# One row block of every second chunk of a graph layer's gathers, fetched row by row from two other queues

## The chip, the cores and the metric

The kernel runs on one core of one Trainium2 chip (trn2). The metric is device time in microseconds (us) of one execution, the median over several.

## What is computed

Two graph convolutions over 6250 nodes with 96 features and 200000 edges that are sorted by their destination. A message is the product of the source node's row with a weight matrix plus the product of the edge's 32 attributes with another; each node takes the maximum over its incoming edges. The reference, cut to what matters:

```python
def _egnn_conv(x, src, dst, edge_attr, W_msg, W_edge, W_root, b):
    msg = x[src] @ W_msg + edge_attr @ W_edge
    agg = jax.ops.segment_max(msg, dst, num_segments=x.shape[0])
    agg = jnp.where(jnp.isneginf(agg), 0.0, agg)
    return agg + x @ W_root + b
...
h = jnp.maximum(_layernorm(x, axis=-1), 0.0)
c1 = jax.nn.leaky_relu(_egnn_conv(h, src, dst, edge_attr, W1_msg, W1_edge, W1_root, b1))
c2 = jax.nn.leaky_relu(_egnn_conv(c1, src, dst, edge_attr, W2_msg, W2_edge, W2_root, b2))
return x + c2
```

## The kernel before

**Stages.** Per layer there is a node stage (the products y = h @ W_msg and the root term for all 49 tiles of 128 nodes), an edge stage, and a gather of the aggregates back to the nodes. y is stored in HBM as `y_table` (6272 rows of 96 fp32) and is also kept in SBUF as three bf16 parts (`y_parts`). The edge stage takes most of the time.

**Edge stage.** The edges, padded to 200704, are laid out as 128 partitions by 1568 steps, so that each partition holds a contiguous run. A chunk is 28 steps, that is 7 groups of 4; there are 56 chunks a layer. Two chunks make a round, the even one (half 0) and the odd one (half 1), each with its own half of `ring`, which holds one 128x96 block of messages per step. All engines run through the 28 rounds in step by semaphores; the loops are written in `rounds`.

**Where the rows of y come from.** Of the 28 blocks of a chunk, 24 are fetched by POOL: one indirect DMA each (`gather_round`, L478), 128 rows of `y_table` by the indices in a column of `meta_sb`. The other four, the "hot" blocks, step 3 of groups 0, 2, 4 and 6 (`HOT`), are made without a gather. DVE builds a one-hot matrix `wide` (`build_onehot`, L808) from the row numbers, and PE multiplies it with `y_parts` in 49 matmuls per block (L1078), on top of the block's edge product (L1074). ACT copies the result from PSUM into `hot_parts` (L687, named `y_and_h` in the trace), and DVE adds its three parts into the ring (`hot_message`, L886). ACT also turns the row numbers of a later chunk into bf16 (`place_hot`, L609), and DVE moves them into PSUM (`move_hot_ids`, L802).

**What DVE does in a chunk.** `same` and `cut` (L846, L849) mark where a run of equal destinations goes on. For each group `own_messages` (L879) adds the gathered rows and PE's edge product (L1065), and four `scan_step`s (L904) carry the running maximum from one step to the next: a strict chain of 1568 steps a layer. A group's own message is issued within the scan of the group before it, after its third step, and the one-hot for the next chunk after the scan of a group that has a hot block.

**Who waits for whom.** `own_messages` waits for the gathers of its group and for PE. `hot_message` waits for ACT's copy. PE's edge product of a group waits until the message that used its PSUM bank four, five or nine groups earlier is done, and its hot block waits for the copy of the hot block two before (two banks) and for its one-hot. ACT's copy waits for the hot message four before (four buffers). POOL's gathers of a chunk wait for the store of the same half one round before (`maxima_stored`), for the indices and for the first group of the chunk before. SP stores a chunk's maxima in two pieces (L376, after 20 and after 28 steps), and loads `meta_sb` (L354), `ea` (L356) and `hot_sb` (L350) two chunks ahead.

```python
own = GROUP * D if g not in HOT else HOT[g] * D
dve.wait_ge(gathered[slot], 16 * (GROUP - (g in HOT)) * (m + 1))
dve.wait_ge(edge_ready, CHUNK_GROUPS * (2 * m + half) + g + 1)
```

## Time and profile before

| | |
|---|---|
| median of 3 runs | 3617.9 us (3614.67 to 3618.93) |
| the profiled execution | 3629.85 us, of which span 3628.0 us |
| busy share of the span | PE 92%, DVE 85%, POOL 75%, PE's weight loads 73%, ACT 10% |
| mean granted clock of TensorE | 0.967 of full |
| indirect DMAs for the edges (L478) | 2688, 2 x 56 x 24 |
| hot blocks | 448, 2 x 56 x 4, of 49 matmuls each |
| traffic | 402 MB, 111 GB/s |

Durations in the rows are those of single instructions. Those of neighbours on one engine overlap, so the cost of an instruction in a row of them is the distance from its start to the start of the next. What ends an engine's idle time stands in brackets; "issue" there means that nothing which the profile shows was waited for. POOL's rows show only the busy part of a gather. SP's DMA instructions are rows of "SPq"; they take time on SP's queue, while the data moves later.

### The profile page before, as it was taken

To read this page: it belongs to the slowest core of one execution; us is meant where nothing else is said; L and a number is where in the kernel's file an instruction comes from. 1 tells how busy PE (TensorE), PEld (TensorE's weight loads), DVE (VectorE), ACT (ScalarE), POOL (GpSimd) and SP (SyncE) were. 2 spreads that over 40 slices of the span, in tenths; PEclk is the share of its full clock that TensorE was granted. 3 is DMA by queue.
4 is the path that set the end of the run, shared out by engine and by line. 5 is a ranking of instruction groups with operands and counts; after the bars stand their busy time and mean duration, and the time that the engine had idled before them with its cause. 6 is when DMAs were issued, how large, how long until landed. Compare 5 with 4: busy or idle time off the path is not lost. (4 is left out here: it accounts for less than half of the span.)

```text
span 3628.0 us, 69057 instructions
## 1 busy us (share of the span) xinstructions
PE 3350.9 (92%) x24911; PEld 2631.3 (73%) x24911; DVE 3093.1 (85%) x5372; ACT 361.7 (10%) x803; POOL 2716.4 (75%) x2866
## 2 busy tenths in 40 slices
PE   6999999999999999999599999999999999999980
PEld 5777777777777777777477777777777777777760
DVE  7998888888888888888668888888888888888882
ACT  7200000000000000000220000000000000000000
POOL 7777777777777777777767777777777777777775
PEclk7999999999999999999679999999999999999995
DMA  6333333333333333333323333333333333333333
GB/s 196 104 117 110 109 109 110 110 109 109 110 109 109 109 110 109 109 110 109 112 76 110 110 109 109 109 110 109 109 109 110 109 109 110 110 109 109 110 109 103
DMA packets 181539, 402.15 MB, mean 111 GB/s; under 512 B 70406, under 2 KB 76230, under 8 KB 181254
## 3 DMA queue, kind: packets, MB, share of 16 engines
q1 hardware_dynamic: 89030, 253.01, 18.4%
q0 software_dynamic: 92480, 148.78, 17.8%
q8 instruction: 14, 0.23, 0.0%
q14 instruction: 15, 0.12, 0.0%
HBM read 240.11 MB, written 161.46 MB: 111 GB/s over the span
## 5 line engine op out<-in xcount | busy, mean ns | idle before, releaser
L478 POOL DMA_INDIRECT ring<-y_table,meta_sb x2688 | 2553.4, 950 | 835.1 <-issue 816.9
L1078 PE MATMUL psum<-y_parts,search_space 128*128 128x288 bf16 x21952 | 2765.0, 286 | 7.7 <-DVE search_space L808 7.7
L1078 PEld LDWEIGHTS psum<-y_parts,search_space 128*128 128x128 bf16 x21952 | 2155.4, 99 | 528.4 <-DVE search_space L808 7.9
L808 DVE TENSOR_TENSOR search_space<-psum,tile_no 128x6272 bf16<-128x6272 bf16 x448 | 1530.7, 3417 | 4.9 <-ACT tile_no L700 4.8
L904 DVE SCALAR_TENSOR_TENSOR ring<-ring,cut 128x96 f32<-128x96 f32 x3135 | 991.0, 316 | 61.8
L879 DVE TENSOR_TENSOR ring<-ring,psum 128x288 f32<-128x288 f32 (+1 forms) x784 | 387.8, 495 | 339.0 <-DMA ring<-y_table,meta_sb 278.4
L1065 PE MATMUL psum<-w_edge_sb,ea 128*128 128x288 f32 (+1 forms) x1568 | 537.4, 450 | 97.1 <-DVE ring L879 94.2
L687 ACT COPY y_and_h<-psum 128x288 f32<-128x288 f32 x448 | 178.7, 399 | 3071.9 <-PE psum L1078 3059.3
L1065 PEld LDWEIGHTS psum<-w_edge_sb,ea 128*128 128x128 f32 x1568 | 259.5, 190 | 241.9 <-DVE ring L879 166.1
L886 DVE TENSOR_REDUCE ring<-y_and_h 128x96 f32<-128x288 f32 x448 | 213.6, 477 | 4.4 <-ACT y_and_h L687 4.3
L1074 PEld LDWEIGHTS psum<-w_edge_sb,ea 128*128 128x128 f32 x896 | 170.7, 191 | 48.4 <-ACT y_and_h L687 1.0
L1074 PE MATMUL psum<-w_edge_sb,ea 128*128 128x96 f32 x896 | 160.7, 261 | 0.6 <-ACT y_and_h L687 0.6
L541 POOL DMA_INDIRECT agg<-maxima,agg_row x98 | 99.6, 1016 | 34.2 <-issue 30.1
L609 ACT ACTIVATE hot_tile<-hot_sb,minus_base 128x512 bf16<-128x512 int32 x113 | 81.7, 723 | 1.4 <-DMA y_table<-y_and_h 1.0
L943 DVE TENSOR_TENSOR agg<-agg,root_sb 128x480 f32<-128x480 f32 (+1 forms) x22 | 13.4, 608 | 78.7 <-DMA agg<-maxima,agg_row 78.7
L1018 PE MATMUL psum<-w_node_sb,hT 96*128 96x96 f32 (+1 forms) x392 | 78.6, 392 | 1.2 <-ACT hT L620 1.2
L1018 PEld LDWEIGHTS psum<-w_node_sb,hT 96*128 96x128 f32 (+1 forms) x392 | 77.7, 306 | 2.2 <-ACT hT L620 2.1
L455 POOL DMA_INDIRECT search_space<-dst_rows,row_i x40 | 42.8, 1070 | 12.1 <-issue 10.7
L802 DVE COPY psum<-hot_tile 128x256 int32<-128x256 int32 x112 | 46.8, 418 | 0.7 <-ACT hot_tile L609 0.7
L1008 PE MATMUL psum<-ident,y_and_h 128*96 128x128 f32 x49 | 13.0, 426 | 30.1 <-DVE y_and_h L948 30.1
L1008 PE MATMUL psum<-ident,ring 128*96 128x128 f32 x49 | 9.9, 372 | 27.5 <-DVE ring L763 24.4
L1008 PEld LDWEIGHTS psum<-ident,y_and_h 128*96 128x96 f32 x49 | 8.3, 192 | 32.5 <-issue 20.0
(87 smaller groups left out, 304.0 us busy)
## 6 DMA issues: line engine op xcount, KB each, us to landing
maxima<-ring SPq DMA_DIRECT2D x112, 960.0 KB, 3.8
ea<-ea_t SPq DMA_DIRECT2D x114, 448.0 KB
ring<-y_table,meta_sb POOLq DMA_INDIRECT x2688, 2.4
maxima<-ring SPq DMA_DIRECT2D x112, 384.0 KB, 2.3
hot_sb<-hot_src SPq DMA_DIRECT2D x114, 256.0 KB
y_table<-y_and_h SPq DMA_DIRECT2D x18, 240.0 KB, 2.6
meta_sb<-meta SPq DMA_DIRECT2D x114, 28.5 KB
rest<-x_rows SPq DMA_DIRECT2D x9, 240.0 KB, 3.5
```

Source lines behind the costliest of these rows:

```text
L478: pool.indirect_dma_start(out=ring_step(slot, j), out_offset=None, in_=y_table[:, :], in_offset=bass.IndirectOffsetOnAxis(ap=meta_sb[:, ha ...
L541: pool.indirect_dma_start(out=agg[:, half, k * D:(k + 1) * D], out_offset=None, in_=maxima[:, :], in_offset=bass.IndirectOffsetOnAxis(ap=a ...
L609: nc.scalar.activation(hot_tile[:, half, :], hot_sb[:, half, :], ACT.Identity, bias=minus_base[:, 0:1]).then_inc(hot_tile_ready, 1)
L687: nc.scalar.copy(hot_parts[:, q, :], hot_bank(half, q)).then_inc(hot_copied, 1)
L808: nc.vector.tensor_tensor(wide[:, q, :, :], hot_ids(half).bitcast(bf16)[:, q * P:(q + 1) * P].unsqueeze(1).to_broadcast((P, NODE_TILES, P) ...
L879: nc.vector.tensor_tensor(ring_group(slot)[:, 0:own], ring_group(slot)[:, 0:own], edge_bank(slot)[:, 0:own], ALU.add).then_inc(msg_ready, 1)
L886: nc.vector.tensor_reduce(ring_step(half * CHUNK_GROUPS + g, HOT[g]), hot_parts[:, q, :].rearrange("p (s d) -> p d s", s=3), axis=AX.X, op ...
L904: nc.vector.scalar_tensor_tensor(ring_step(slot, j), prev, cut[:, half, g * GROUP + j:g * GROUP + j + 1], ring_step(slot, j), ALU.add, ALU ...
L1018: last = nc.tensor.matmul(node_ps(half, term)[:, k * D:(k + 1) * D], hT[rows, half, k * P:(k + 1) * P], w_node_sb[rows, stage, term * D:(t ...
L1065: nc.tensor.matmul(edge_bank(slot)[:, 0:own], features, w_edge_sb[:, layer, 0:own], start=True, stop=True).then_inc(edge_ready, 1)
L1074: nc.tensor.matmul(hot_bank(half, q)[:, 0:D], features, w_edge_sb[:, layer, own:own + D], start=True, stop=False, skip_group_check=True)
L1078: last = nc.tensor.matmul(hot_bank(half, q), wide[:, q, k, :], y_parts[:, k, :, :].rearrange("p s d -> p (s d)"), start=False, stop=k == N ...
```

## The change

A fifth group, 5, gets a place in `HOT`, and group 6 is taken out of the groups that go the one-hot way: these are now 0, 2, 4 and 5 (`HOT_GROUPS`, still four blocks a chunk, `BLOCKS`). The block of group 6, step 3 (`ROWWISE`) is now fetched: in every odd chunk, and in the even chunk of each layer's first round, by POOL like the others; in the even chunks of the other 27 rounds by 128 single DMAs of one row (384 bytes) each, 64 from SP's queue and 64 from ACT's. The row block of group 5, step 3, which POOL gathered, goes the one-hot way instead. So POOL issues 24 gathers in an odd chunk and 23 in an even one.

Row numbers come from a small tile `row_ids` in SBUF, loaded in two pieces from `hot_src`. `fetch_rows` reads 8 or 16 of them into registers with one load and then issues a DMA a row. SP fetches 40 rows in the odd chunk before (16, 16 and 8, after the store of the even chunk has landed and the odd chunk's first step is done) and 24 at the start of the even chunk itself. ACT fetches 8 rows after each of its four copies of the odd chunk, and 8 after each of the four of the even chunk. DVE waits for all 128 in `own_messages` of group 6. SP's load of `hot_sb` now waits for one more `place_hot`. The last round of each layer is written out instead of being part of the loop.

```diff
-HOT = {0: 3, 2: 3, 4: 3, 6: 3}
+HOT = {0: 3, 2: 3, 4: 3, 5: 3, 6: 3}
 HOTS = len(HOT)
+ROWWISE = 6
+HOT_GROUPS = [g for g in HOT if g != ROWWISE]
+BLOCKS = len(HOT_GROUPS)
+BATCH = 16
+IDS_PARTS = ((0, 72), (72, P))
+SYNC_FETCHES = (((0, 16, 0), (16, 16, 1), (32, 8, 3)), ((72, 16, 2), (88, 8, 3)))
+SCALAR_FETCHES = (((40, 8, 0), (48, 8, 0), (56, 8, 1), (64, 8, 1)), ((96, 8, 2), (104, 8, 2), (112, 8, 3), (120, 8, 3)))
...
+        def fetch_rows(eng, fetch, landed):
+
+            first, count, part = fetch
+            _, rows = nc.values_load_multi_w_load_instructions(
+                row_ids[0:1, first:first + count], engines=[eng.engine],
+                min_val=0, max_val=NODE_ROWS - 1,
+                skip_runtime_bounds_check_because="src holds node numbers, as for the indirect gathers")
+            for p, row in enumerate(rows, first):
+                eng.dma_start(ring_step(ROWWISE, HOT[ROWWISE])[p:p + 1, :], y_table[bass.ds(row, 1), :]
+                              ).then_inc(landed[part], 16)
...
             def edge_round(i, m):
                 for half in range(2):
-                    sp.wait_ge(hot_tile_ready, 2 * m + half + 1)
+                    if half == 0 and not first_round(i):
+                        sp.wait_ge(ids_in[1], 16 * (m - layer))
+                        sp.nop(nofuse=True)
+                        for fetch in SYNC_FETCHES[1]:
+                            fetch_rows(sp, fetch, sync_rows_in)
+                    sp.wait_ge(hot_tile_ready, 2 * m + half + 2)
                     load_hot(bass.ds(2 * i + half + 2, 1), half)
+                    if not last_round(i):
+                        first, end = IDS_PARTS[half]
+                        sp.dma_start(row_ids[0:1, first:end],
+                                     hot_src[bass.ds(2 * i + 2, 1), 0, BLOCKS * P + first:BLOCKS * P + end]
+                                     ).then_inc(ids_in[half], 16)
+                    if half == 1 and not last_round(i):
+                        sp.wait_ge(maxima_stored[0], 32 * (m + 1))
+                        sp.wait_ge(steps_done, CHUNK * (2 * m + 1) + 1)
+                        sp.nop(nofuse=True)
+                        sp.wait_ge(ids_in[0], 16 * (m - layer + 1))
+                        sp.nop(nofuse=True)
+                        for fetch in SYNC_FETCHES[0]:
+                            fetch_rows(sp, fetch, sync_rows_in)
...
-                                if HOT.get(g) == j:
+                                if g in HOT_GROUPS and HOT[g] == j:
+                                    continue
+                                if g == ROWWISE and HOT[g] == j and half == 0 and not first_round(i):
                                     continue
...
                             nc.scalar.copy(hot_parts[:, q, :], hot_bank(half, q)).then_inc(hot_copied, 1)
+                            if fetches:
+                                if half == 1 and q == 0:
+                                    act.wait_ge(maxima_stored[0], 32 * (m + 1))
+                                    act.wait_ge(steps_done, CHUNK * (2 * m + 1) + 1)
+                                    act.nop(nofuse=True)
+                                    act.wait_ge(ids_in[0], 16 * (m - layer + 1))
+                                if half == 0 and q == 0:
+                                    act.wait_ge(ids_in[1], 16 * (m - layer))
+                                if q == 0:
+                                    act.nop(nofuse=True)
+                                fetch_rows(act, fetches[q], scalar_rows_in)
...
+                    if g == ROWWISE and half == 0:
+                        dve.wait_ge(gathered[slot], 16 * ((GROUP - 1) * (m + 1) + layer + 1))
+                        if not first_round(i):
+                            for landed in (*sync_rows_in, *scalar_rows_in):
+                                dve.wait_ge(landed, 16 * BATCH * (m - layer))
+                    else:
+                        dve.wait_ge(gathered[slot], 16 * (GROUP - (g in HOT_GROUPS)) * (m + 1))
```

**ACT's queue**, first round of the first layer, from the row numbers of the odd chunk on. Before:

```order
L609 ACTIVATE hot_tile<-hot_sb,minus_base 128x512 [waits hot_in1,y_stored1,y_stored0]
L687 COPY y_and_h<-psum 128x288 [waits hot_ready] x4
L609 ACTIVATE hot_tile<-hot_sb,minus_base 128x512 [waits onehot_ready,hot_in0]
L687 COPY y_and_h<-psum 128x288 [waits hot_msg_ready,hot_ready] x4
L566 ACTIVATE junk_act,in_row<-search_space,node_mid 128x448 [waits signs_ready,rows_in3]
```

With the change (L655 is the L609 of before, L738 its L687; the pair of L332 stands eight times after each load, shown twice after the first and once after the second):

```order
L655 ACTIVATE hot_tile<-hot_sb,minus_base 128x512 [waits onehot_ready,hot_in0]
L738 COPY y_and_h<-psum 128x288 [waits hot_msg_ready,hot_ready]
L327 TENSOR_LOAD row_ids [waits maxima_stored0,steps_done,ids_in0]
L332 ISA
L332 DMA ring<-y_table 1x96
...
L738 COPY y_and_h<-psum 128x288 [waits hot_msg_ready,hot_ready]
L327 TENSOR_LOAD row_ids
L332 ISA
L332 DMA ring<-y_table 1x96
```

Between the first and the second copy of the odd chunk stand a load that waits for the even chunk's store and the odd chunk's first step, and eight pairs of a register operation (ISA) and a DMA; between the later copies the same without that wait.

**DVE's queue**, last even chunk of a layer, from the fourth group (group 3) of the scan on. Before (L904 is a step of the scan, L879 an own message, L886 a hot message, L808 a one-hot):

```order
L904 SCALAR_TENSOR_TENSOR ring<-ring,cut 128x96 x4
L879 TENSOR_TENSOR ring<-ring,psum 128x384
L904 SCALAR_TENSOR_TENSOR ring<-ring,cut 128x96
L808 TENSOR_TENSOR search_space<-psum,tile_no 128x6272
L904 SCALAR_TENSOR_TENSOR ring<-ring,cut 128x96 x2
L886 TENSOR_REDUCE ring<-y_and_h 128x96
L904 SCALAR_TENSOR_TENSOR ring<-ring,cut 128x96
L879 TENSOR_TENSOR ring<-ring,psum 128x288
L904 SCALAR_TENSOR_TENSOR ring<-ring,cut 128x96 x5
L808 TENSOR_TENSOR search_space<-psum,tile_no 128x6272
```

With the change (L972, L947, L954 and L870 are these four):

```order
L972 SCALAR_TENSOR_TENSOR ring<-ring,cut 128x96 x3
L954 TENSOR_REDUCE ring<-y_and_h 128x96
L972 SCALAR_TENSOR_TENSOR ring<-ring,cut 128x96
L947 TENSOR_TENSOR ring<-ring,psum 128x288
L972 SCALAR_TENSOR_TENSOR ring<-ring,cut 128x96
L870 TENSOR_TENSOR search_space<-psum,tile_no 128x6272
L972 SCALAR_TENSOR_TENSOR ring<-ring,cut 128x96 x3
L947 TENSOR_TENSOR ring<-ring,psum 128x384
L972 SCALAR_TENSOR_TENSOR ring<-ring,cut 128x96 x5
L870 TENSOR_TENSOR search_space<-psum,tile_no 128x6272
```

The fourth hot message moves ahead of the third one-hot; the own message of group 5 is 288 wide now and that of group 6 is 384 wide. The number of instructions of each kind is the same, apart from that.

**POOL's queue** in the loop of a layer. Before:

```order
L470 ISA [waits maxima_stored0]
L478 DMA ring<-y_table,meta_sb 128x96 [waits steps_done]
L478 DMA ring<-y_table,meta_sb 128x96 x23
L470 ISA [waits maxima_stored1,meta_in1]
L478 DMA ring<-y_table,meta_sb 128x96 [waits steps_done]
```

With the change:

```order
L514 ISA [waits maxima_stored0]
L524 DMA ring<-y_table,meta_sb 128x96 [waits steps_done]
L524 DMA ring<-y_table,meta_sb 128x96 x22
L514 ISA [waits maxima_stored1,meta_in1]
L524 DMA ring<-y_table,meta_sb 128x96 [waits steps_done]
```

One gather of the even chunk is gone; its waits are the same.

## Rows read from the trace of the kernel before

**Rows 1.** The page: span, busy time of each engine, and its costliest groups

```profile
span 3628.0 us, 69057 instructions
PE 3350.9 (92%) x24911; PEld 2631.3 (73%) x24911; DVE 3093.1 (85%) x5372; ACT 361.7 (10%) x803; POOL 2716.4 (75%) x2866
...
L478 POOL DMA_INDIRECT ring<-y_table,meta_sb x2688 | 2553.4, 950 | 835.1 <-issue 816.9
```

**Rows 2.** Windows: busy us and instructions of each engine in 1500 us of edge stage

```profile
200.00:1700.00 1500.00, 1457.48 (x10964) 1138.14 (x10962) 1329.06 (x2302) 113.77 (x251) 1135.43 (x1196) 1.00 0.36 111
```

**Rows 3.** Waits: engine and line, released by, us in total, times, longest

```profile
DVE ring L879 <- DMA ring<-y_table,meta_sb: 278.4, 270, 6.0
...
POOL ring L478 <- DVE ring L904: 13.7, 45, 0.3
```

**Rows 4.** Timeline of DVE, end of an even chunk and start of an odd one

```profile
1008.87 0.45 DVE L879 TENSOR_TENSOR ring<-ring,psum 128x288 f32<-128x288 f32 x1
1009.25 1.78 DVE L904 SCALAR_TENSOR_TENSOR ring<-ring,cut 128x96 f32<-128x96 f32 x5
1010.95 3.42 DVE L808 TENSOR_TENSOR search_space<-psum,tile_no 128x6272 bf16<-128x6272 bf16 x1
1014.28 0.18 DVE L846 TENSOR_TENSOR same<-meta_sb 128x28 f32<-128x28 int32 x1
...
1015.89 1.04 DVE L904 SCALAR_TENSOR_TENSOR ring<-ring,cut 128x96 f32<-128x96 f32 x3
```

**Rows 5.** The same odd chunk later: hot messages of groups 2 and 4, own message of group 4

```profile
1022.70 0.48 DVE L886 TENSOR_REDUCE ring<-y_and_h 128x96 f32<-128x288 f32 x1
...
1029.61 0.48 DVE L886 TENSOR_REDUCE ring<-y_and_h 128x96 f32<-128x288 f32 x1
...
1030.22 0.45 DVE L879 TENSOR_TENSOR ring<-ring,psum 128x288 f32<-128x288 f32 x1
```

**Rows 6.** Timeline of ACT: three copies in a row and the conversion of row numbers

```profile
1009.53 0.40 ACT L687 COPY y_and_h<-psum 128x288 f32<-128x288 f32 x1 [6.93 <-PE psum L1078]
1016.86 0.40 ACT L687 COPY y_and_h<-psum 128x288 f32<-128x288 f32 x1 [6.93 <-PE psum L1078]
1025.67 0.40 ACT L687 COPY y_and_h<-psum 128x288 f32<-128x288 f32 x1 [8.42 <-PE psum L1078]
1026.07 0.72 ACT L609 ACTIVATE hot_tile<-hot_sb,minus_base 128x512 bf16<-128x512 int32 x1
```

**Rows 7.** Timeline of PE, hot blocks and the edge product between

```profile
1003.25 6.17 PE L1078 MATMUL psum<-y_parts,search_space 128*128 128x288 bf16 x49
...
1010.58 6.17 PE L1078 MATMUL psum<-y_parts,search_space 128*128 128x288 bf16 x49
...
1018.69 0.75 PE L1065 MATMUL psum<-w_edge_sb,ea 128*128 128x288 f32 x2 [1.30 <-DVE ring L879]
...
1019.47 6.17 PE L1078 MATMUL psum<-y_parts,search_space 128*128 128x288 bf16 x49
```

**Rows 8.** Timeline of SP's queue: a chunk's two loads

```profile
1011.73 0.35 SPq L354 DMA_DIRECT2D meta_sb<-meta  x1
1012.26 0.35 SPq L356 DMA_DIRECT2D ea<-ea_t  x1
```

**Rows 9.** The same queue at the start: the one-row loads of the biases

```profile
2.61 0.40 SPq L338 DMA_DIRECT2D w_node_sb<-bias  x1
3.05 0.49 SPq L337 DMA_DIRECT2D w_node_sb<-w_node  x1
```

**Rows 10.** DMA issues: bytes each, median us to landing

```profile
maxima<-ring SPq DMA_DIRECT2D x112, 384.0 KB, 2.3
```

**Rows 11.** ACT's one load that fetches from memory, at the start

```profile
0.75 1.28 ACT L557 ACT_TABLE_LOAD   x1 [0.75 <-PEq L1162]
```

More of the change, by code:

```diff
@@ L263, in build @@
         gathered = [sem(f"gathered{s}") for s in range(2 * CHUNK_GROUPS)]
+        sync_rows_in = [sem(f"sync_rows_in{b}") for b in range(4)]
+        scalar_rows_in = [sem(f"scalar_rows_in{b}") for b in range(4)]
+        ids_in = [sem("ids_in0"), sem("ids_in1")]
         edge_ready = sem("edge_ready")
@@ L297, in rounds, with first_round, last_round @@
         def rounds(eng, layer, body, after_first=None):
-            if layer == 0:
-                body(0, 0)
-                if after_first:
-                    after_first()
-                with eng.Fori(1, ROUNDS) as i:
-                    body(i, i)
-            else:
-                with eng.Fori(0, ROUNDS) as i:
-                    body(i, i + ROUNDS)
+            first = ROUNDS * layer
+            body(0, first)
+            if after_first:
+                after_first()
+            with eng.Fori(1, ROUNDS - 1) as i:
+                body(i, i + first)
+            body(ROUNDS - 1, first + ROUNDS - 1)
+        def first_round(i):
+            return isinstance(i, int) and i == 0
+        def last_round(i):
+            return isinstance(i, int) and i == ROUNDS - 1
+        def fetch_rows(eng, fetch, landed):
[7 more added lines that the diff above has]
+                              ).then_inc(landed[part], 16)
         def past(n):
@@ L679, in hot_round @@
                         if past(2 * m + half):
-                            act.wait_ge(onehot_ready, HOTS * (2 * m + half))
+                            act.wait_ge(onehot_ready, BLOCKS * (2 * m + half))
                         place_hot(1 - half)
-                        for q in range(HOTS):
-                            hots = HOTS * (2 * m + half) + q + 1
+                        fetches = []
+                        if half == 0 and not first_round(i):
+                            fetches = list(SCALAR_FETCHES[1])
+                        if half == 1 and not last_round(i):
+                            fetches = list(SCALAR_FETCHES[0])
+                        for q in range(BLOCKS):
+                            hots = BLOCKS * (2 * m + half) + q + 1
                             act.wait_ge(hot_ready, hots)
-                            if past(hots - HOTS):
-                                act.wait_ge(hot_msg_ready, hots - HOTS)
+                            if past(hots - BLOCKS):
+                                act.wait_ge(hot_msg_ready, hots - BLOCKS)
                             nc.scalar.copy(hot_parts[:, q, :], hot_bank(half, q)).then_inc(hot_copied, 1)
+                            if fetches:
[9 more added lines that the diff above has]
+                                fetch_rows(act, fetches[q], scalar_rows_in)
                 rounds(act, layer, hot_round, count_other_rows if layer == 0 else None)
@@ L851, in edge_round @@
                         dve.wait_ge(cut_ready, 2 * m + half + 1)
-                        own_messages(m, half, 0)
-                        if 0 in HOT:
+                        own_messages(i, m, half, 0)
+                        if 0 in HOT_GROUPS:
                             hot_message(m, half, 0)
@@ L882, in hot_message @@
                 def hot_message(m, half, g):
[L884 to L885 removed]
+                    q = HOT_GROUPS.index(g)
+                    dve.wait_ge(hot_copied, BLOCKS * (2 * m + half) + q + 1)
                     nc.vector.tensor_reduce(
@@ L897, in scan_step @@
                         dve.wait_ge(msg_ready, CHUNK_GROUPS * (2 * m + half) + g + 1)
-                    if HOT.get(g) == j:
-                        dve.wait_ge(hot_msg_ready, HOTS * (2 * m + half) + list(HOT).index(g) + 1)
+                    if g in HOT_GROUPS and HOT[g] == j:
+                        dve.wait_ge(hot_msg_ready, BLOCKS * (2 * m + half) + HOT_GROUPS.index(g) + 1)
                     if past(step):
@@ L931, in carry_runs @@
                 if layer == 0:
-                    for q in range(1, HOTS):
+                    for q in range(1, BLOCKS):
                         build_onehot(q, 0, CHUNKS + 1)
@@ L977, in _ @@
             dve.wait_ge(signs_ready, UNDER_SIGNS)
-            for q in range(2, HOTS):
+            for q in range(2, BLOCKS):
                 build_onehot(q, 0, 1)
```

56 lines of the change are left out of this document (27 added, 29 removed).

## The prediction

> **What bounds the kernel now.** I read the page first. PE is the busiest engine, then DVE, then POOL with 75% [rows 1]; by busy shares POOL would not be the bound. But POOL's costliest group has, beside its 2553 us of busy time, 835 us of idle time, of which 817 are "issue": nothing in the profile was waited for. So a gather costs POOL more than its busy time. The window over 1500 us of the edge stage gives the price: 1196 gathers, so 1.254 us each [rows 2], and a chunk of 24 takes 30.1 us, a round of two 60.2 us. Then the waits: DVE's own messages waited 278 us for gathered rows, while POOL waited only 13.7 us in all for DVE [rows 3]. POOL never stops, and DVE follows it: the edge stage runs at the pace of POOL's issue.
>
> The floors of the others, if they never waited. DVE is busy 88.6% of the window, so 26.7 us of a chunk, 53.3 a round. PE's hot blocks follow each other at 7.33 us with two groups' edge products between [rows 7]; four blocks with seven groups come to 28.7 us a chunk (four times 7.33, less 0.6 for the missing group), 57.4 a round. ACT works some 2.3 us a chunk: four copies of 0.40 and one conversion of 0.72 [rows 6]. PE runs far ahead: its third copy of the odd chunk is made at 1016.86 [rows 6], when DVE has just begun that chunk, at 1014.28 [rows 4], and needs it only at 1029.61 [rows 5].
>
> **What POOL saves.** One gather in each of 27 rounds of two layers: 54 times 1.254 us is 67.7 us. A round is then 47 gathers, 58.9 us. That is still above DVE's 53.3 and PE's 57.4, so this saving is whole as long as nothing new takes over. The number of hot blocks, one-hots and hot messages is unchanged, 448. Moving the fourth block from group 6 to 5 makes DVE need its copy earlier: in the odd chunk the message of group 4 starts 15.9 us after the chunk does [rows 4, 5]; one message and three steps (0.36 each) later, at about 17.3, comes the new hot message. Eight more semaphore waits on DVE a round are small beside DVE's 5.6 us of slack.
>
> **What SP and ACT get.** A row is a register operation and a DMA. The nearest row is SP's own pair of that kind: from the load of the indices to the load of `ea`, 0.53 us [rows 8]. One-row loads at the start, without a register operation, are 0.44 us apart [rows 9], the low end. The high end is the longest there, 0.49, with the 0.18 us gap that a register operation leaves [rows 8]: 0.67. I take 0.53, on SP and, as no DMA is issued by ACT now, on ACT too. A load of 8 or 16 numbers into registers has no row. Its low end is a register operation's 0.18 us, its high end ACT's only load from memory, 1.28 us [rows 11]; I take 0.9, nearer the high one, since it too must read a memory. The Trainium skill ("DMA: Bandwidth & Descriptors", section on latency and other measured facts) gives such a load a floor of about 0.6 us; with that the sums below come out 0.3 us lower a load, and no row here shows it.
>
> SP: 64 rows are 34 us and five loads 4.5; with its other ten DMAs SP is busy 44 of 59 us. In the odd chunk its 40 rows start 2 us after the chunk and end about 26 us after it, so the store of the first 20 steps, due some 20 us into the chunk, goes 6 us late. POOL asks for that store a whole chunk later, so this costs nothing. The 24 rows of the even chunk follow the second store and end near 47 us after the odd chunk's start; DVE needs them at about 53 (58.9 and 2, less the 7.5 below). Hidden, with 4 us to spare after a landing of 2.3 us (the smaller store's, the nearest) [rows 10].
>
> **ACT is the close call.** Call b what 8 rows cost it: 0.9 + 8 x 0.53 = 5.1 us (0.18 + 8 x 0.44 = 3.7 to 1.28 + 8 x 0.67 = 6.6). In the odd chunk ACT makes the first copy early, then its queue stands until DVE's first step is done, 2 us into the chunk (1015.89 and 0.36) [rows 4], where before it went straight on. Behind that wait stand, in order, eight batches, seven more copies of 0.40 and the conversion of 0.72; counting 0.40 with each batch, the last row is issued 8b + 3.9 later, lands after 2.3, and releases DVE's own message of group 6 in the even chunk. From there to the first step of the next odd chunk DVE takes 7.4 us (1008.87 to 1016.25) [rows 4], 7.5 with a message of 384. So this loop gives a round no less than 8b + 13.7 us. With b = 5.1 that is 54.5, under 58.9. It takes over from POOL at b = 5.65, and the gain is gone at b = 5.81. If a copy runs beside the next batch's issue (ACT's queue need not wait for it), both are 0.4 higher.
>
> What is late on the way: the second copy comes b + 0.4 = 5.5 after DVE's first step, at 7.5 in the chunk, needed at 8.4 (1022.70 less 1014.28; before, it was made at 1009.53) [rows 4 to 6]. The third at 13.0, needed at 15.3 [rows 5]. The fourth at 18.5, needed at 17.3: DVE waits 1.2 us, out of its 3.4 us of idle time in a chunk, most of which is now spent on waiting for gathers; it ends the chunk no later. PE's fourth block waits for the second copy, 5.5 after DVE's first step, where it now starts 3.2 after it (1019.47) [rows 7]; it stands there 1.3 us already, waiting for DVE [rows 7], and PE's 57.4 a round from one such block to the next fits into 58.9. All this costs nothing in the likeliest case.
>
> **Sum.** Against the profiled execution: 3629.85 - 67.7 = 3562 us. That execution is 12 us above the median of the runs, so the median comes to 3617.9 - 67.7 = 3550 us.
>
> **Rivals.**
> A. **ACT's queue becomes the bound: slower.** It decides from b = 5.81 on, 0.7 us above what I take, for instance with a row at 0.57 and a load at 1.28. A round is then 8b + 13.7: at b = 6.1, the middle between 5.81 and a little under the high end, 62.5 us, 2.3 over now, times 54 is 124 us: 3742 us. At the high end, 6.6, it is 66.5 a round and 3958 us. For it: ACT's price for a DMA isn't in this profile at all, and every batch counts eight times. Against: the copies may overlap, and SP's pair is measured. Also from the Trainium skill, "Runtime: NRT & Kernel Launch", launch sequence: loads into registers at about 0.2 us per register, which is 1.6 us for 8 numbers. By that b would be 5.8 and the gain just gone, before any overlap; no row here shows it.
> B. **A part of the gain.** b between 5.65 and 5.81, or DVE's late fourth copy not fully covered: a round near 59.6, half the saving, 3584 us.
> C. **PE becomes the bound: slower.** Read literally PE is busy 97.2% of the window, 58.5 us of a round. If the 2.3 us for which the second copy now holds its fourth block come on top, a round is 60.8, times 54 is +32: 3650 us. Against: PE's rows overlap, the distances give 57.4, and it already waits there.
> D. **No change.** Were POOL's gap part of what DVE or PE allows, a gather less would move nothing: 3618 us. POOL's even spacing and its 13.7 us speak against it.
> E. **The rows land late by SP**: the change doesn't take them off the path. With the high prices its 40 rows take 31 us and its 24 rows 19, and with the two stores and two loads between them the last row lands at 55.6, 2.2 past DVE's need: a round of 61.1 us, 3667 us.
>
> **How the numbers follow.** Forecast 0.50 (b up to 5.65), B 0.08, D with crossings near the break-even 0.05, A 0.30, C 0.04, E 0.03. A measurement of this kernel can tell about 0.2%, 7 us, from no change. Faster is the forecast and B, 0.58; same 0.05; slower A, C and E, 0.37. The forecast's own range is 3540 to 3565. The whole range reaches down to 3538, 12 us under, for gathers that also land earlier, and up until no more than 2 in 10 is left out: about half of A lies above b = 6.14, which is a round of 62.8 and 3760 us, so 0.15 is beyond that.
>
> **What would show it.** Right: POOL's gathers still 1.25 us apart with no idle time for DVE, 2634 of them, a round of 58.9 us, ACT's L332 DMAs about 0.53 apart. The waits of POOL for L972 stay small. Wrong by A: DVE's hot message or its own message of group 6 waits for ACT's copies or rows in every round, and POOL waits for DVE's scan. Wrong by C: PE without idle time. Wrong by D: POOL idle at each chunk's start. If ACT's DMA is cheap and the time doesn't fall by 60 us or more, the whole reading of POOL as the bound is wrong.

## The result and the profile after

The changed kernel takes 3551.8 us (median of 4 runs, 3550.8 to 3552.7) where the kernel before takes 3618.4 beside it: a ratio of 0.9818, 95% interval 0.9801 to 0.9835, so 66.6 us less. The forecast was 3550 us, with 67.7 us less.

From the page, to be set beside [rows 1] (the group is the gathers; L524 is the L478 of before):

```profile
span 3549.7 us, 91566 instructions
PE 3327.1 (94%) x24911; PEld 2637.9 (74%) x24911; DVE 3084.4 (87%) x5372; ACT 367.1 (10%) x803; POOL 2655.9 (75%) x2812
...
q10 hardware_dynamic: 6912, 1.34, 0.2%
q14 instruction: 32, 0.25, 0.0%
...
L524 POOL DMA_INDIRECT ring<-y_table,meta_sb x2634 | 2496.3, 948 | 818.4 <-issue 800.3
```

54 gathers fewer, the same idle time of "issue" after each. q10, ACT's queue, is new: 6912 packets for 3456 rows, two a row (that the second one is for the semaphore is a guess). q14, the queue that fetches instructions, is quoted because an experiment turns on it. Busy time of PE and DVE has not changed; their shares rose since the span is shorter.

The same 1500 us of edge stage as in [rows 2]:

```profile
200.00:1700.00 1500.00, 1483.16 (x11251) 1171.15 (x11249) 1362.47 (x2373) 120.03 (x259) 1134.75 (x1198) 1.00 0.40 113
```

POOL issued 1198 gathers, 1.252 us each [rows 2: 1.254]; but a round now has 47, so it is 58.8 us long (below, the prediction's 58.9 is used). PE is busy for 98.9% of the window, and nothing became slower: its rows overlap, as the prediction said of rival C.

Waits (engine and line, released by, us in total, times, longest), to be read against [rows 3]:

```profile
DVE ring L947 <- DMA ring<-y_table,meta_sb: 208.0, 209, 7.1
...
PE psum L1142 <- ACT y_and_h L738: 48.4, 36, 3.7
...
DVE ring L954 <- ACT y_and_h L738: 33.4, 30, 4.6
...
DVE ring L947 <- DMA ring<-y_table: 13.7, 13, 1.2
```

DVE still waits for gathered rows (those with `meta_sb`), 208 us instead of 278, and POOL waits only 2.2 us in all for DVE's scan, so DVE still follows POOL. For the rows that SP and ACT fetch (the last line) it waits in 13 of 54 rounds, 13.7 us in all. New, too, are the two waits for ACT's copies: PE waits 36 times for a copy, as foreseen, and DVE 30 times. Over 54 rounds that is 0.9 and 0.6 us a round, less than the 1.5 us between PE's floor and POOL's round and the 5.6 us of slack of DVE, and neither sets the pace.

ACT, three copies of an odd chunk, its conversion, and a copy of the even chunk; beside [rows 6]:

```profile
1000.59 0.40 ACT L738 COPY y_and_h<-psum 128x288 f32<-128x288 f32 x1 [15.54 <-issue]
1001.49 3.03 ACTq L332 DMA_DIRECT2D ring<-y_table  x8
1004.70 0.40 ACT L738 COPY y_and_h<-psum 128x288 f32<-128x288 f32 x1 [3.71 <-issue]
1005.59 3.04 ACTq L332 DMA_DIRECT2D ring<-y_table  x8
1008.79 0.40 ACT L738 COPY y_and_h<-psum 128x288 f32<-128x288 f32 x1 [3.69 <-issue]
...
1014.95 0.40 ACT L738 COPY y_and_h<-psum 128x288 f32<-128x288 f32 x1 [0.95 <-PE psum L1146]
1015.96 3.93 ACTq L332 DMA_DIRECT2D ring<-y_table  x8
1022.27 0.40 ACT L738 COPY y_and_h<-psum 128x288 f32<-128x288 f32 x1 [6.93 <-PE psum L1146]
...
1037.09 3.11 ACTq L332 DMA_DIRECT2D ring<-y_table  x8
```

In the odd chunk a batch with its copy takes 4.11 us (1004.70 less 1000.59, and 4.09 again): ACT's idle time before the copy is its own issue. In the even chunk the copies are 7.3 us apart and released by PE, so there ACT has time left. The last row of the round is issued at 1040.20 (1037.09 and 3.11).

Minimum, median and maximum of the new instructions (ns):

```profile
L332 ACTq DMA_DIRECT2D ring<-y_table x3456: 213/213/988, 125.7 to 3429.3; - x192
```

```profile
L327 ACTq TENSOR_LOAD <-row_ids x432: 711/722/2085, 124.8 to 3425.6; - x144
L327 SPq TENSOR_LOAD <-row_ids x270: 772/1136/2168, 124.8 to 3418.4; - x135
```

On ACT a DMA of one row is busy for 0.21 us, and with its register operations and gaps eight of them take 3.03, which is (3.03 - 0.21) / 7 = 0.40 us from one to the next. ACT's load of 8 numbers takes 0.72 us; SP's median, a load of 16, takes 1.14, and its shortest 0.77.

SP's queue, the end of the 40 rows of an odd chunk, its stores, and the 24 rows of the even one; to be read beside [rows 8]:

```profile
1000.01 16.45 SPq L332 DMA_DIRECT2D ring<-y_table  x35
1016.71 3.06 SPq L420 DMA_DIRECT2D maxima<-ring  x2
...
1022.69 10.77 SPq L332 DMA_DIRECT2D ring<-y_table  x24
```

DVE, in the odd chunk the third and the fourth hot message, the own message of group 5 and the twentieth step; in the even chunk the own message of group 6, which needs all 128 rows, and then `same`, the start of the next odd chunk; to be read beside [rows 4, 5]:

```profile
1009.37 0.47 DVE L954 TENSOR_REDUCE ring<-y_and_h 128x96 f32<-128x288 f32 x1
...
1011.29 0.47 DVE L954 TENSOR_REDUCE ring<-y_and_h 128x96 f32<-128x288 f32 x1
...
1012.00 0.46 DVE L947 TENSOR_TENSOR ring<-ring,psum 128x288 f32<-128x288 f32 x1
1012.38 0.31 DVE L972 SCALAR_TENSOR_TENSOR ring<-ring,cut 128x96 f32<-128x96 f32 x1
...
1047.70 0.55 DVE L947 TENSOR_TENSOR ring<-ring,psum 128x384 f32<-128x384 f32 x1 [0.76 <-DMA ring<-y_table,meta_sb]
...
1053.15 0.23 DVE L908 TENSOR_TENSOR same<-meta_sb 128x28 f32<-128x28 int32 x1
```

The fourth hot message starts with no wait, 2.1 us after its copy ended (1008.79 and 0.40). The own message of group 6 starts 7.5 us after ACT's last row and 14.2 us after SP's (1022.69 and 10.77); what it waits for, 0.76 us, are POOL's gathers (`meta_sb` among the sources). The odd chunk shown began one round before 1053.15, at about 994.3.

PE, beside [rows 7]:

```profile
1001.05 0.46 PE L1142 MATMUL psum<-w_edge_sb,ea 128*128 128x96 f32 x2 [1.36 <-ACT y_and_h L738]
1001.34 6.17 PE L1146 MATMUL psum<-y_parts,search_space 128*128 128x288 bf16 x49
...
1023.32 6.17 PE L1146 MATMUL psum<-y_parts,search_space 128*128 128x288 bf16 x49
...
1030.01 6.17 PE L1146 MATMUL psum<-y_parts,search_space 128*128 128x288 bf16 x49
```

The blocks follow each other at 7.33 us (1001.34 to 1023.32 are three) and once a chunk at 6.69: 28.7 a chunk and 57.3 a round without a wait. The wait of 1.36 us for ACT's copy, once a round, fits between 57.3 and 58.9.

### The profile page after: what moved, and what is told of

Same layout as the page of the kernel before. It is cut to its first block and busy times, and to the rows that moved or that the text cites. A ratio compares the mean times of both kernels' runs of the same rounds, so it can differ in the third digit from the quotient of the medians.

```text
span 3549.7 us, 91566 instructions
## 1 busy us (share of the span) xinstructions
PE 3327.1 (94%) x24911; PEld 2637.9 (74%) x24911; DVE 3084.4 (87%) x5372; ACT 367.1 (10%) x803; POOL 2655.9 (75%) x2812
## 3 DMA queue, kind: packets, MB, share of 16 engines
q10 hardware_dynamic: 6912, 1.34, 0.2%
## 5 line engine op out<-in xcount | busy, mean ns | idle before, releaser
L524 POOL DMA_INDIRECT ring<-y_table,meta_sb x2634 | 2496.3, 948 | 818.4 <-issue 800.3
L870 DVE TENSOR_TENSOR search_space<-psum,tile_no 128x6272 bf16<-128x6272 bf16 x448 | 1530.0, 3416 | 4.8 <-ACT tile_no L762 4.8
L972 DVE SCALAR_TENSOR_TENSOR ring<-ring,cut 128x96 f32<-128x96 f32 x3135 | 990.0, 316 | 62.1 <-DVE ring L972 0.5
L947 DVE TENSOR_TENSOR ring<-ring,psum 128x288 f32<-128x288 f32 (+1 forms) x784 | 386.3, 493 | 244.0 <-DMA ring<-y_table,meta_sb 208.0
L1133 PE MATMUL psum<-w_edge_sb,ea 128*128 128x288 f32 (+1 forms) x1568 | 508.9, 441 | 1.8 <-ACT root_sb L685 1.8
L738 ACT COPY y_and_h<-psum 128x288 f32<-128x288 f32 x448 | 178.5, 398 | 2560.9 <-PE psum L1146 1489.6
L954 DVE TENSOR_REDUCE ring<-y_and_h 128x96 f32<-128x288 f32 x448 | 213.4, 476 | 33.4 <-ACT y_and_h L738 33.4
L655 ACT ACTIVATE hot_tile<-hot_sb,minus_base 128x512 bf16<-128x512 int32 x113 | 81.6, 722 | 431.0 <-issue 371.6
```

The lines of the kernel that those rows point to most:

```text
L524: pool.indirect_dma_start(out=ring_step(slot, j), out_offset=None, in_=y_table[:, :], in_offset=bass.IndirectOffsetOnAxis(ap=meta_sb[:, ha ...
L655: nc.scalar.activation(hot_tile[:, half, :], hot_sb[:, half, :], ACT.Identity, bias=minus_base[:, 0:1]).then_inc(hot_tile_ready, 1)
L738: nc.scalar.copy(hot_parts[:, q, :], hot_bank(half, q)).then_inc(hot_copied, 1)
L870: nc.vector.tensor_tensor(wide[:, q, :, :], hot_ids(half).bitcast(bf16)[:, q * P:(q + 1) * P].unsqueeze(1).to_broadcast((P, NODE_TILES, P) ...
L947: nc.vector.tensor_tensor(ring_group(slot)[:, 0:own], ring_group(slot)[:, 0:own], edge_bank(slot)[:, 0:own], ALU.add).then_inc(msg_ready, 1)
L954: nc.vector.tensor_reduce(ring_step(half * CHUNK_GROUPS + g, HOT[g]), hot_parts[:, q, :].rearrange("p (s d) -> p d s", s=3), axis=AX.X, op ...
```

## The experiments

The theory: POOL's issue, 1.25 us a gather whatever it fetches, is the bound; the rows are hidden while the loop through ACT's queue is shorter than POOL's round. Rivals: the gain comes from the new order or from less gathered data; the rows cost something already; ACT's queue is no bound at any size near this.

**The new order alone.** The fourth hot block in group 5, and block 6 gathered by POOL in every chunk; no rows.

```diff
-                                if g == ROWWISE and HOT[g] == j and half == 0 and not first_round(i):
-                                    continue
-                        for fetch in SYNC_FETCHES[0]:
-                            fetch_rows(sp, fetch, sync_rows_in)
...
```

> The one-hot block is moved from group 6 to group 5 and the last round is written out, but POOL gathers the row block of group 6 in every chunk and nothing is fetched by SP or ACT. Theory (POOL's issue sets the pace): 48 gathers a round as before, 60.2 us a round, 3618 us within 7 us. Rival (the gain comes from the new order of the hot blocks, since PE waits less for DVE): 3580 us or less.

3613.9 us, ratio 0.9988 (0.9978 to 0.9997): some 4 us of the 67 (1 to 8 by the interval) come with the move, as expected. The rest comes with the gather.

**The rows left out.** The gather is left out and nothing comes in its place: in the even chunks group 6 adds what lies in the ring.

```diff
                         if half == 0 and not first_round(i):
-                            fetches = list(SCALAR_FETCHES[1])
...
-                        for fetch in SYNC_FETCHES[1]:
-                            fetch_rows(sp, fetch, sync_rows_in)
```

> The row block that the change fetches row by row in the even chunks is left out altogether: POOL doesn't gather it, no engine fetches it, and the messages of that step are made from what lies in the ring. Theory (the row fetches of SP and ACT are hidden): the time of the changed kernel, 3552 us within 5 us. Rival (the fetches cost something on the path, through ACT's late copies that PE waited 48 us for): 3540 us or less.

3545.4 us, ratio 0.9799 (0.9783 to 0.9815), beside the full change's 0.9818. This is 6.4 us under the changed kernel, a little more than the 5 that were allowed to the theory, and short of the rival's 3540. So 128 rows a round from the two queues cost some 6 us by the medians, and perhaps nothing: the two intervals overlap, and in the profiled execution without rows, which took 3551.9 us, POOL issued 1198 gathers in the same window, as many as with them.

**Three gathers fewer still.** The rows left out as before, and three more gathers a round with them (44 instead of 47: step 3 of group 1 in both chunks, and that of group 6 in the odd one too), to find the next bound.

```diff
-                                if g == ROWWISE and HOT[g] == j and half == 0 and not first_round(i):
+                                if g == ROWWISE and HOT[g] == j and not first_round(i):
+                                    continue
+                                if g == 1 and j == 3:
                                     continue
```

> As rows_out, and the gathers of group 6 step 3 of the odd chunks and of group 1 step 3 of all chunks are left out too: 44 gathers a round instead of 47 (two more out of the even and odd chunk, and one), nothing in their place. Theory: POOL's 44 x 1.253 = 55.1 us fall below PE's floor of 57.3 us a round, so the time stops falling at PE: 3618 - 54 x 2.9 = 3461 us or a little above, some 90 us under the changed kernel and not the 205 us that POOL alone would give (3350). Rival (DVE is the next bound or POOL still is): 3350 to 3400 us, with PE idle.

3462.6 us, ratio 0.9583 (0.9560 to 0.9607), where 3461 or a little more was expected. Its window and two of its waits:

```profile
200.00:1700.00 1500.00, 1475.91 (x11225) 1169.01 (x11222) 1365.18 (x2390) 123.14 (x278) 1084.45 (x1149) 0.99 0.39 112
```

```profile
DVE ring L933 <- ACT y_and_h L718: 193.3, 114, 4.6
POOL ring L508 <- DVE ring L951: 110.8, 84, 2.7
```

1149 gathers by 44 a round are 57.4 us a round: PE's 57.3, and no longer 44 times 1.25, which is 55.1. Now POOL waits for DVE and DVE for copies of blocks that PE has only just made. This is the floor that the prediction read off the distances of PE's blocks, met at a busy share of PE of 98.4% (1475.91 of 1500).

**Half a gather.** Four of the 47 gathers of a round fetch rows for 64 partitions only; the other half of those blocks is left as it is.

```diff
-                                    out=ring_step(slot, j), out_offset=None, in_=y_table[:, :],
-                                    in_offset=bass.IndirectOffsetOnAxis(ap=meta_sb[:, half, t:t + 1], axis=0),
+                                    out=ring_step(slot, j)[0:n, :], out_offset=None, in_=y_table[:, :],
+                                    in_offset=bass.IndirectOffsetOnAxis(ap=meta_sb[0:n, half, t:t + 1], axis=0),
```

> In the changed kernel POOL's gathers of step 3 in groups 1 and 3 take the rows of the first 64 partitions only; the other 64 rows of these blocks keep what lies in the ring. Four of 47 gathers a round are halved. Theory A (a gather's price is fixed, per instruction): 3552 us, and all gathers 1.25 us apart. Theory B (it goes by rows): the halved gathers are 0.6 us shorter, a round 58.9 - 2.5 = 56.4, so PE's 57.3 binds: 3552 - 54 x 1.6 = 3466 us. Between the two if a part is fixed.

```profile
1019.94 0.94 POOL L525 DMA_INDIRECT ring<-y_table,meta_sb  x1 [0.30 <-issue]
1021.19 0.91 POOL L525 DMA_INDIRECT ring<-y_table,meta_sb  x1 [0.31 <-issue]
1022.40 1.04 POOL L525 DMA_INDIRECT ring<-y_table,meta_sb  x1 [0.30 <-issue]
```

3552.3 us, ratio 0.9800 (0.9783 to 0.9816), as the full change, and 1197 gathers in the window where the full change has 1198. The gather of half the rows (1021.19) takes 1.21 us to the next, one of all 1.25. The price is one of the instruction, not of its 128 rows: leaving out a gather pays, halving it does not. That is why a whole block had to go to the other queues.

**ACT's queue made longer.** Of each batch's eight rows, the first four, five, six or seven are fetched a second time, into a spare tile that nobody reads. Once a round ACT also waits for the spare rows of the round before; that holds nothing up, as its first row goes out 1.32 us after the start of DVE's first step both here (1072.06 and 1070.74, six extra rows) and in the changed kernel (1056.15 and 1054.83).

```diff
+                if landed is scalar_rows_in and p - first < 6:
+                    eng.dma_start(spare[p:p + 1, :], y_table[bass.ds(row, 1), :]).then_inc(spare_in, 16)
```

> As extra6, with four rows of eight fetched twice. In extra6 the round was 62.7 us, and a second fetch of a row took 0.307 us on ACT's queue, so one row a batch less is 2.5 us a round less. Theory (a loop through ACT's batches that binds only above POOL's 58.9 us): 62.7 - 2 x 2.46 = 57.8 us, below POOL, so the time is the changed kernel's, 3552 us within 8 us, though 256 more rows a layer round pair are fetched and ACT's loop is refetched in every round. Rival (every extra row costs in proportion, two thirds of extra6's 201 us): 3680 us.

> As extra6, with five rows of eight fetched twice. Theory: 62.7 - 2.46 = 60.2 us a round, 1.3 us above POOL's 58.9: 3552 + 54 x 1.3 = 3622 us, within 25 us, so that the gain is just gone. Rival (proportional to the rows): 3719 us.

> The changed kernel, with six of the eight rows of each of ACT's batches fetched a second time into a spare tile: ACT's batch with its copy grows from 4.1 us to some 6.2 to 6.4 us. Theory (a loop DVE's first step, ACT's eight batches, last row, DVE's message of group 6, first step: 8 times the batch and 10.5 us): 60.1 to 61.7 us a round, 3615 to 3700 us, and DVE and PE wait for ACT's copies and rows in every round. Rival (ACT's batches needn't fit into a round in that way, only their sum of about 52 us): 3552 us, no cost.

> Seven of eight rows of each of ACT's batches fetched a second time. Theory (the round is the loop through ACT's queue once that is above POOL's 58.9 us): eight extra DMAs at some 0.33 us each more than with six, so 59.8 + 2.6 = 62.4 us a round without the stall for the loop's code, 58.9 to 62.4 times 54 over 3552, 3741 us; with the stall of 2.9 in both layers 65.3 and about 3898. Rival (extra6 was slow for its stall alone, ACT's queue is no bound yet): at most 3552 + 54 x 2.9 = 3709 with it, 3552 without.

| extra rows a batch | median us | ratio (interval) | batch with copy, us | q14 packets |
|---|---|---|---|---|
| 0 | 3551.8 | 0.9818 (0.9801 to 0.9835) | 4.11 | 32 |
| 4 | 3558.0 | 0.9808 (0.9791 to 0.9824) | 5.38 | 158 |
| 5 | 3565.9 | 0.9834 (0.9818 to 0.9851) | 5.63 | 33 |
| 6 | 3753.5 | 1.0373 (1.0356 to 1.0390) | 5.94 | 284 |
| 7 | 3882.9 | 1.0732 (1.0714 to 1.0751) | 6.2 | 285 |

Up to five it costs little or nothing: the intervals of four and five overlap that of none (the kernel before took 3625.8 beside these two). At six the time jumps by 188 us. That ACT's queue takes over once it is long enough is shown. But the expectation for five, 3622 within 25, missed, and so did that for six, at most 3700. An extra DMA adds (5.94 - 4.11) / 6 = 0.305 us to a batch, and one more in each of eight batches 2.4 us to a round; the jump is 3.5 us a round (188 / 54) from a loop that was still under 58.9. The trace of six has the rest. On DVE: the first step of an odd chunk, the own message of group 6, the first step of the next odd chunk. On ACT: the last rows of the first of these chunks, and the conversion at the head of ACT's loop. Then two of DVE's waits, and the instruction queue.

```profile
1008.07 1.02 DVE L979 SCALAR_TENSOR_TENSOR ring<-ring,cut 128x96 f32<-128x96 f32 x3
...
1063.68 0.56 DVE L954 TENSOR_TENSOR ring<-ring,psum 128x384 f32<-128x384 f32 x1 [2.37 <-DMA ring<-y_table]
...
1070.74 1.01 DVE L979 SCALAR_TENSOR_TENSOR ring<-ring,cut 128x96 f32<-128x96 f32 x3
```

```profile
1033.36 0.58 ACTq L334 DMA_DIRECT2D ring<-y_table  x2
1036.82 0.72 ACT L660 ACTIVATE hot_tile<-hot_sb,minus_base 128x512 bf16<-128x512 int32 x1 [9.81 <-issue]
```

```profile
DVE ring L961 <- ACT y_and_h L743: 339.4, 165, 6.6
...
DVE ring L954 <- DMA ring<-y_table: 126.6, 54, 2.7
```

```profile
q14 instruction: 284, 2.33, 0.2%
```

The loop is the predicted one: first step, rows, own message of group 6 waiting for them (54 times, once a round), first step of the next odd chunk, 62.7 us (1008.07 to 1070.74). DVE's waits for late copies are longer in sum, 339 us against 127, but the copies stand in the same queue of ACT. TensorE's granted clock is lower here (0.97 in the window of [rows 2], 1.00 in the changed kernel), but that does not make the loop: ACT's copies waited for PE only 19 times, while PE waited 178 us for them. But between ACT's last row of the odd chunk, over at 1033.94, and the conversion at the loop's head lie 2.9 us in which nothing is waited for. They come once a round, and the instruction queue moved 2.33 MB instead of 0.25. These 2.9 with 8 times 5.94 and the 10.5 of the expectation are 61.3; the missing 1.4 fit with a few slow DMA issues of this round (0.84 us at 1029.83 and 0.97 at 1058.67, where 0.21 is the median).

**The same code elsewhere.** 40, then 80 do-nothing instructions stand once ahead of each of ACT's two loops.

```diff
+                for _ in range(40):
+                    eng.nop(nofuse=True)
             with eng.Fori(1, ROUNDS - 1) as i:
```

> The kernel with six of eight rows of ACT's batches fetched twice, unchanged but for 40 do-nothing instructions that stand once ahead of each of ACT's two loops (outside them), so that the loop's code lies elsewhere in memory. Theory A (of the 3.8 us that its round is longer than the loop through ACT's queue accounts for, 2.9 are a stall at ACT's loop head for the loop's own code, which depends on how the code lies, since the version with five extra rows had no such stall): if the stall goes, a round falls from 62.7 to 59.8 us and the time from 3753 to about 3600 us, with the packets of the instruction queue down from 284 to about 32; if it stays, the time does too, at 3753 +- 8. The time and those packets move together, in one or both layers (one layer alone: about 3676). Theory B (ACT's queue itself costs that much, the stall is only where it shows): 3753 us whatever the packets do.

> The same with 80 do-nothing instructions ahead of each loop. Theory A: one of a few levels, 3600 (no layer with the stall), 3676 (one) or 3753 us (both), by the packets of the instruction queue, about 32, 158 or 284. Theory B: 3753 us in any case.

3753.7 us (ratio 1.0378, 1.0359 to 1.0396) and 3757.0 (1.0397, 1.0376 to 1.0418), both with 284 packets and the same stall. Placement by so much does not matter. Time and packets both stayed, which does not yet tell the two theories apart.

**No jump back.** ACT's 26 middle rounds of a layer are written out instead of looped over, still with six extra rows.

```diff
-            with eng.Fori(1, ROUNDS - 1) as i:
-                body(i, i + first)
+            if body.__name__ == "hot_round":
+                for i in range(1, ROUNDS - 1):
+                    body(i, i + first)
+            else:
+                with eng.Fori(1, ROUNDS - 1) as i:
+                    body(i, i + first)
```

> The kernel with six of eight rows of ACT's batches fetched twice, with ACT's 26 middle rounds of each layer written out one after the other in place of a loop, so that ACT never jumps back; the other engines keep their loops. Theory A (the stall at ACT's loop head, 2.9 us a round, is the jump back to code that is no longer at hand, and it lies whole on the path): ACT's row numbers are converted within 1 us of the last row of the odd chunk's batches, a round falls from 62.7 to 59.8 us, the time from 3753 to about 3600 us (3590 to 3615). Rival B (the stall is only where ACT's queue shows time that it needs anyhow, or is given back by other waits): 3753 us as before. Rival C (code fetched all the time costs as much, in more places): the stall is spread, with gaps of a few us at other places of ACT's queue, and the time between 3680 and 3760 us.

The same place in ACT's queue, and the waits:

```profile
1051.41 0.58 ACTq L338 DMA_DIRECT2D ring<-y_table  x2
1052.10 0.72 ACT L664 ACTIVATE hot_tile<-hot_sb,minus_base 128x512 bf16<-128x512 int32 x1 [6.70 <-issue]
```

```profile
DVE ring L965 <- ACT y_and_h L747: 258.8, 116, 6.4
...
DVE ring L958 <- DMA ring<-y_table: 68.9, 51, 2.6
```

3622.8 us, ratio 1.0002 (0.9991 to 1.0013), 8 us above the range of theory A and far from both rivals. The stall is gone: the conversion starts 0.1 us after the last row, and in the whole trace ACT was never idle for more than 7.0 us before a conversion, where the looped version had up to 10.1. Nor did it move elsewhere whole, as the time fell by 131 us. The instruction queue still moved 159 packets and 1.30 MB, about half of the looped version's: code that is fetched straight on did not stop ACT like this. A round is 58.9 + (3622.8 - 3551.8) / 54 = 60.2 us. So the jump back cost (3753.5 - 3622.8) / 54 = 2.4 us a round, most of the 2.9 that the trace shows; the other 1.3 of the 3.7 are the queue's length proper. With 60.2 the other rows of the table fall into place. One extra row more or less in each batch is 2.4 us a round. Five extra rows are 60.2 - 2.4 = 57.8, hidden under 58.9, and their trace has no such stall (33 packets; it is of the fastest of four runs, which spread from 3549.5 to 3570.0, and the others were not traced). Seven are 62.7 + 2.4 = 65.1, measured 58.9 + 331 / 54 = 65.0. The version with four has the stall in its second layer alone and can afford it: 57.8 less another 2.4 is 55.4, and even with the whole 3.8 us that its trace shows there the loop is about POOL's 58.9. The packets count the layers: over the 32 of the changed kernel there are 126 more with the stall in one layer (158) and 252 more with it in both (284). The Trainium skill ("Runtime: NRT & Kernel Launch", section on instruction fetch mechanics) says that a taken branch whose target is outside the fetched window makes the engine wait for a fetch; the stall at the loop's head, gone when nothing branches, agrees. That a fetch of code is what ACT waits for is not shown beyond these packets. Which loops have the stall stays open too: five extra rows have it nowhere, four in one layer, six and seven in both, and 40 or 80 instructions ahead change nothing.

**One queue for all.** SP fetches all 128 rows, ACT none.

```diff
                         for fetch in SYNC_FETCHES[1]:
                             fetch_rows(sp, fetch, sync_rows_in)
+                        for fetch in SCALAR_FETCHES[1]:
+                            fetch_rows(sp, fetch, scalar_rows_in)
```

> SP fetches all 128 rows, 72 in the odd chunk and 56 in the even one, ACT none. Theory (the placement sets a loop: from DVE's first step in the odd chunk 72 rows at 0.42 us and five loads at about 1.0, the two stores and two loads behind them, 56 rows and five loads or so, the landing, and DVE's 7.5 us to the next first step: 35 + 2 + 28 + 2.5 + 7.5 = 75 us a round): 3618 + 54 x 15 = 4420 us, between 4300 and 4500. Rival (only SP's total work counts, 128 x 0.42 + 10 + 5 = 69 us a round): 4090 us. Second rival (SP's queue has room): 3552 us.

```profile
1026.74 35.27 SPq L332 DMA_DIRECT2D ring<-y_table  x72
1062.27 1.07 SPq L424 DMA_DIRECT2D maxima<-ring  x2
...
1064.82 1.02 SPq L382 DMA_DIRECT2D ea<-ea_t  x1
1072.00 27.47 SPq L332 DMA_DIRECT2D ring<-y_table  x56
```

```profile
DVE ring L947 <- DMA ring<-y_table: 1505.1, 54, 28.8
```

4812.5 us, ratio 1.3272 (1.3250 to 1.3294). DVE's own message of group 6 waited for the rows in each of the 54 rounds, 28 us. The expectation, 4300 to 4500, had the mechanism and fell short in size. SP's queue is the loop: 35.3 and 27.5 us of rows, the stores, and 6.2 us between the load of `ea` (over at 1065.84) and the first of the 56 rows, of which a register load is about 1.1. The rest of that gap, some 5 us, stands at the head of SP's loop, and q14 moved 2.50 MB; that it is the same kind of stall was not tried here. So the rows had to be split over two queues for this change to pay.

## Why the prediction was right

**POOL's issue is the bound; 54 gathers by 1.254 us.** Right, and nearly the whole of the saving: 66.6 us measured, 67.7 predicted. The price per gather stayed 1.252, and is one of the instruction (half a gather saved nothing). From the move alone to the rows left out, which differ by these gathers, the time falls by 3613.9 - 3545.4 = 68.5 us, the predicted 67.7. That the full change comes within 1.1 us of the forecast is partly luck: the move gave some 4 us and the rows cost some 6, both put at nothing in the sum, both about as large as the spread of the runs, and they nearly cancel.

**The floors of the others.** PE's 57.4 was confirmed twice: by its block distances, and as the pace itself, 57.4, once POOL had only 44 gathers. The busy share of 97% in [rows 2], and 98.9% after, is not a floor. DVE's 53.3 was not put to the test, as no version came under 57.

**What a row and a load cost.** Mis-sized, on the safe side. A row costs 0.40 us on ACT where 0.53 was taken (range 0.44 to 0.67, so it lies below the whole range): the row taken, SP's pair of loads [rows 8], was of large transfers, and the one-row loads [rows 9] came nearer. A load of 8 numbers takes 0.72 where 0.9 was taken. So b, as the formula counts it, is 4.11 - 0.40 = 3.7 us, the low end of the range, where 5.1 was taken. The Trainium skill's floor for such a load ("DMA: Bandwidth & Descriptors", section on latency and other measured facts) of about 0.6 us is close to the trace's 0.72. The 0.2 us per register that the Trainium skill states for loads from HBM ("Runtime: NRT & Kernel Launch", section on instruction fetch mechanics, where the prediction names the launch sequence) does not carry over to these numbers, which lie in SBUF: 8 would take 1.6 us and 16 would take 3.2, and the traces have 0.72 and 1.14.

**The loop through ACT's queue.** The mechanism was right and is shown by the longer queues. Its length was to be 8b + 13.7, which with b = 3.7 is 43.3; from the other side, 60.2 less 48 extra DMAs of 0.305 is 45.6. So by its own work ACT's queue has 13 to 15 us to spare a round, where the prediction gave it 4.4 and put 0.30 on rival A. In the changed kernel the last row still goes out only 7.5 us before its use, as in the even chunk ACT waits for PE's blocks between its batches; the formula left that wait out, rightly for a queue that has become the bound. One part was not in the formula at all: the stall at the loop's head, which the changed kernel does not show.

**Late copies.** The fourth copy was to be 1.2 us late; it is early by 2.1, as the batches are shorter. That PE would stand for the second copy for 2.3 us a round at no cost was right in kind: 48 us in all, 1.36 us in the round shown.

**SP's rows.** The 40 rows were to end 26 us after the odd chunk's start and end at 22 (1016.46 less 994.3), so the store of the first 20 steps goes at 1016.71. It was to be 6 us late and is 4.0, since the twentieth step ends at 1012.69 (1012.38 and 0.31); POOL waited for a store of maxima once in the whole trace, 0.3 us. The 24 rows were to end near 47 and end at 39 (1033.46). SP has twelve other DMAs a round, not ten, as the two loads of `row_ids` come on top; at these prices that is 1 us.

**The rivals.** A did not happen, as a batch costs less than was taken; the kernel with six extra rows is A, at 62.7 us a round with its stall. B did not either: b is far from 5.65 and the fourth copy is early. C fell, as PE was busier and the time shorter. D fell with the first two experiments. E needs rows on SP alone to appear: there it is worth 1261 us.

## What to carry to other kernels

When an engine's instructions follow each other at an even distance with "issue" as the only idle time, its price is that distance and not its busy time; what helps is fewer instructions, not smaller ones, and work moved to idle queues cost little or nothing here up to the point where the loop through those queues was as long as the bound. Work out that loop with every small DMA in it (here 0.40 us for one row with its register operations), and split it over queues before making one of them longer. In a loop of many small instructions also look at the loop's head and at the instruction queue's packets: a jump back cost 2.4 us a round here. The packets alone do not show a stall; the written-out version had 159 and none at that place.

## What the hardware showed that was not expected

- A stall of ACT at its loop's head: 2.9 us in the trace, 2.4 of them on the path, with 2.33 MB on the instruction queue instead of 0.25, and gone when the loop is written out. It came for ACT with six and seven extra rows, with four in one layer only, and not with five.
- DMAs issued while another queue's large store is under way take longer: a batch of 8 took 3.93 us at 1015.96, with SP's store of maxima at 1016.71, and 3.03 otherwise; the longest issue was 988 ns against a median of 213. That the store is the cause is read from the times, and was not tried.
- An indirect DMA for 64 partitions costs POOL 1.21 us to the next, for 128 partitions 1.25, at 384 bytes a partition.
